# Memory attention: the third projection unit moves behind the next scores and the odd update in TensorE's order

### What is the reference?

```python
def step(carry, seg):
    mem, z = carry
    qq, kk, vv = seg
    sigma_q = jax.nn.elu(qq) + 1.0
    scores = jnp.einsum('bhsk,bhtk->bhst', qq, kk) / scale
    scores = jnp.where(causal_mask, scores, -jnp.inf)
    att_dot = jax.nn.softmax(scores, axis=-1) @ vv
    att_mem = sigma_q @ mem / (sigma_q @ z)
    sigma_k = jax.nn.elu(kk) + 1.0
    delta = vv - sigma_k @ mem / (sigma_k @ z)
    mem_new = mem + jnp.einsum('bhsk,bhsv->bhkv', sigma_k, delta)
    z_new = z + sigma_k.sum(axis=-2, keepdims=True).transpose(0, 1, 3, 2)
    att = beta * att_mem + (1.0 - beta) * att_dot
    out = att.reshape(Bsz, SEG, H * DV) @ Wo
    return ((mem_new, z_new), out)
```

### What does the change do?

In each pair PE issues the third projection unit (the values of the next half) behind the scores of the next pair and the odd segment's update, where it issued it ahead of both. Nothing else changes, and the other engines keep their order.

```diff
                 mm.then_inc(probs_turned.sem, 1)
                 if project:
                     project_out(x.q - 1, range(HEADS // 2, HEADS))
-                next_unit(2)
                 if x.has_next_pair:
                     score(x.n + 1, x.next_h, x.next_b, 1 - x.p)
                 update(x.n, ODD)
+                next_unit(2)
                 if x.has_next_pair:
                     turn_sigma(x.n + 1, x.next_h, x.next_b, 1 - x.p)
```

### Where does the old version spend its time?

The page is one execution under the profiler, slowest core; times in us unless marked ns, Lnnn a source line. Parts: engine busy times, 40 slices in busy tenths (PEclk is TensorE's granted clock), DMA queues, the critical chain, the costliest instruction groups (busy, mean ns, idle before and its releaser), DMA issues. The chain is left out here.

```text
span 1986.4 us, 36286 instructions
## 1 busy us (share of the span) xinstructions
PE 1723.4 (87%) x11248; PEld 1278.3 (64%) x11248; DVE 1302.0 (66%) x4080; ACT 1102.4 (55%) x2359; POOL 451.8 (23%) x758
## 2 busy tenths in 40 slices
PE   2999999999999999998389966798989999964997
PEld 2899988888989989997278854132322323234886
DVE  5777777777767777775724465887877878438233
ACT  3776776767766767774234532055556655642343
POOL 1222222222222222221022302211211212132232
PEclk9999999999999999999589977599989989977999
DMA  4000010000100000000400015600500400020000
GB/s 131 29 4 3 3 46 2 4 3 9 41 5 3 5 13 5 1 3 3 151 17 0 0 44 143 73 1 1 65 1 10 56 1 1 2 67 0 1 22 21
DMA packets 42437, 49.41 MB, mean 25 GB/s; under 512 B 7057, under 2 KB 35633, under 8 KB 42289
## 3 DMA queue, kind: packets, MB, share of 16 engines
q1 hardware_dynamic: 42288, 47.56, 10.6%
HBM read 36.85 MB, written 10.50 MB: 24 GB/s over the span
## 5 line engine op out<-in xcount | busy, mean ns | idle before, releaser
L1697 ACT ACTIVATE att_probs<-att_keyed_ps 128x1024 f32<-128x1024 f32 (+3 forms) x320 | 270.5, 895 | 238.6 <-PE att_keyed_ps L1645 237.9
L1630 PE MATMUL att_rows_ps<-stacks_k,stacks_q 96*128 96x512 bf16 (+3 forms) x640 | 243.9, 387 | 50.2 <-DVE att_maxima L1720 20.9
L1720 DVE TENSOR_REDUCE att_maxima<-att_rows_ps 128x1 f32<-128x512 f32 x384 | 250.5, 703 | 50.4 <-PE att_rows_ps L1630 48.1
L1630 PEld LDWEIGHTS att_rows_ps<-stacks_k,stacks_q 96*128 96x128 bf16 x640 | 62.7, 98 | 277.6 <-DVE att_maxima L1720 161.9
L840 POOL TENSOR_TENSOR mem_weighted_memory<-mem_from_memory,mem_beta 128x512 f32<-128x512 f32 x64 | 81.5, 1273 | 585.0 <-ACT mem_from_memory L1037 585.0
L1645 PE MATMUL att_keyed_ps<-stacks_q,stacks_k 99*128 99x512 bf16 (+3 forms) x640 | 173.3, 359 | 1.9 <-ACT att_probs L1697 1.2
L1037 ACT ACTIVATE mem_from_memory<-mem_read_ps,mem_inv_den 64x128 f32<-64x128 f32 x512 | 144.1, 356 | 42.0 <-DVE mem_inv_den L1136 39.1
L912 PE MATMUL mem_read_ps<-mem_memory,mem_sigma 128*128 128x129 f32 x1024 | 141.5, 280 | 22.3 <-DVE mem_memory L1157 16.2
L1661 PE MATMUL att_out_ps<-att_probs,att_v_ones 128*32 128x512 f32 (+3 forms) x1280 | 153.0, 551 | 7.6 <-POOL att_probs L1582 6.2
L521 POOL TENSOR_TENSOR ffn_hidden_lo<-ffn_hidden,ffn_hidden_hi 128x512 fp32r<-128x512 f32 x64 | 82.7, 1292 | 308.9 <-ACT ffn_hidden_hi L498 308.9
L922 PE MATMUL mem_update_ps<-mem_neg_delta,mem_sigma_k 64*128 64x128 f32 x1024 | 147.8, 285 | 3.3 <-DVE mem_neg_delta L1141 3.1
(11 more groups left out here) (252 smaller groups left out, 4490.7 us busy)
## 6 DMA issues: line engine op xcount, KB each, us to landing
stacks_q<-q_parts SPq DMA_DIRECT2D x18, 256.0 KB, 15.0
stacks_k<-k_parts SPq DMA_DIRECT2D x18, 256.0 KB, 16.8
q_parts<-qkv_parts SPq DMA_DIRECT2D x24, 128.0 KB
k_parts<-qkv_parts SPq DMA_DIRECT2D x8, 384.0 KB, 4.0
in_x<-L_attn_x SPq DMA_DIRECT2D x4, 512.0 KB, 5.9
raw_k<-L_attn_Wk SPq DMA_DIRECT2D x4, 512.0 KB, 5.1
raw_q<-L_attn_Wq SPq DMA_DIRECT2D x4, 512.0 KB, 5.8
raw_v<-L_attn_Wv SPq DMA_DIRECT2D x4, 512.0 KB, 6.5
```

The source lines that it names most:

```text
L1630: pe.matmul(rows_ps[:, h % 2, 0:width], q_stack[0:MAX_ROW, g % 2, c, h, r * P:(r + 1) * P], k_stack[0:MAX_ROW, g % 2, h, kc * CHUNK:kc * C ...
L1697: act.activation(probs[:, s % 2, hp, :, off:CHUNK], keyed_ps[:, hp, :, off:CHUNK], ACT.Exp).then_inc(exped, 1)
L1720: last = dve.reduce_max(to[:, kc + 1:kc + 2], ps, AX_X)
```

### What were the times without the change?

| what | before |
| --- | --- |
| time, median of 3 runs | 1988.95 us (1986.69 to 1991.97) |
| span of the profiled execution | 1986.4 us |
| PE busy | 1723.4 us (87%) |
| DVE busy | 1302.0 us (66%) |
| ACT (ScalarE) busy | 1102.4 us (55%) |
| from 50 to 900 us: PE / DVE / ACT busy | 817.23 / 616.50 / 598.10 us of 850 |
| granted clock of PE from 50 to 900 us | 0.99 |

### What did the forecast say?

TensorE was taken to set the pace. A loss of 0.35 us in each of 48 pairs, 17 us, plus part of up to 9 us of feedback, made 21 us: 2010 us predicted, range 1994 to 2029.

### What happened to the run time?

Slower: a run takes 0.83% more time than it did.

The changed kernel takes 2005.71 us (median of 4 runs, 2000.36 to 2007.22) against 1988.95 us: a ratio of 1.0083, with a 95% interval of 1.0065 to 1.0101. It is slower by about 17 us. Its profiled execution spans 2005.5 us against 1986.4.

The account below looks back on a forecast made before the run.

Parts of the forecast that it names:

- its one regular wait: TensorE ahead of the even read: waits 0.4 to 0.5 us for the updated memory, 13.4 us in all; would vanish.
- the later read: Next even read in pairs without output projection: starts near 430.9 where it started at 430.55.
- the new wait: TensorE ahead of the odd update: waits for VectorE's neg_delta 0.65 us, or 0.8 with the semaphore.
- the feedback: Where two pairs without output projection follow each other (32): neg_delta later by 0.2 to 0.3 us more, up to 9 us.
- From the update to the next even read: TensorE's stream there: update 1.08, unit 1.35, transposes of sigma 0.5 and weighted values 1.06 us.
- In the fourth pair nothing changes: Fourth pair of each quad: the output projection covers neg_delta, so no change there.
- the sum ahead of the feedback: New wait larger than the old one: +0.35 us a pair in 48 pairs without output projection, 17 us.
- The way to a faster time: Memory and neg_delta both come sooner, the 13.4 us of waits vanish: about 1975 us; faster by over 0.3% had chance 0.10.

### Why was the prediction right?

The main cause of the measured loss is this: TensorE used to run a projection unit of about 1.4 us while VectorE finished `neg_delta` of the odd segment (the operand that the update of the memory needs), and with the unit moved behind the update TensorE stands still for 0.88 us in each pair without output projection. The waits for `neg_delta` add up to 36.6 us between 150 and 900 us, against 13.4 us of waits for the memory that they replace. Two pairs of runs show it from both sides. With the update alone moved ahead of the unit the kernel took 2157.29 us, with the scores alone 1987.50, as before. And in the changed kernel with 1.1 us of VectorE's bookkeeping, the copy and the sum of the keys (0.94 of its stream), put behind `neg_delta` it took 1970.46 us, while the same edit in the kernel before left 1986.12.

Point by point:

- The prediction said that TensorE sets the pace and its one regular wait is that for the memory, and that this wait would vanish. It did: the memory is ready 1.37 us ahead of its read. The prediction's reason, the later read, is one part of it: counted from the odd read, the next even read starts 7.18 us later instead of 6.80. The larger part is that the memory is ready after 5.81 us instead of 6.56, which the last section traces to `neg_max`, VectorE's negated row maxima of the scores.
- It put the new wait at 0.8 us: 0.65 until `neg_delta` is there and 0.15 for the way over the semaphore. Measured: 0.88 us, of which 0.83 until `neg_delta` ends (435.34) and only 0.05 from there to the update (435.39). The semaphore was sized too large, and no row stood behind its 0.15; the feedback of the next point filled its place.
- It named a feedback of 0.2 to 0.3 us by which `neg_delta` itself comes later, and took only part of it. In the quad from 396.67 to 451.96 us it came in full: `neg_delta` starts 2.09 to 2.10 us after the odd read, against 1.86 to 1.92. In others it is smaller: in pairs 50 to 52 it is 2.00 to 2.02 against 1.86 to 2.00. The route was another than the one named. ScalarE's read-out of the memory waits for the denominators, not for its exponentials, in both kernels (0.61 us before, 0.16 after), and the denominators now start 1.43 us after the even read instead of 1.19. They stand behind VectorE's mix (attention and memory part added up), and the mix waits 1.75 us for the weighted values, which TensorE now issues right ahead of the even read. Most of these 0.24 us pass on over the read-out and the copy `att_hi` (4.44 us after the even read instead of 4.27) to `att_lo` and `neg_delta`, and TensorE's odd read comes 0.07 us sooner after the even one.
- From the update to the next even read 3.99 us were predicted and 3.91 measured: the weighted values took 0.90 for 1.06, the transposes of sigma 0.43 for 0.50, the unit 1.50 for 1.35. These errors and those of the two points above nearly cancel.
- "In the fourth pair nothing changes" was nearly so: 17.39 us became 17.30. The prediction had no term for the change of the group of heads.
- So 21 us against 17 is in part luck. Over the first 59 pairs the 40 without output projection and away from a change of group grew by 0.35 us on average, which is the sum ahead of the feedback; the 4 us added for the feedback did not show. The 14 pairs with output projection gave back 1.9 us in all, and the five others, at the changes of group, lost 4.2, neither of them foreseen.
- The way to a faster time, in which `neg_delta` comes earlier and the 13.4 us of waits vanish, did not come with this change. It is a real one: it took one more edit, on VectorE, and gave 1970 us.

### What carries over to other kernels?

Work that an engine does between the issue of a request and the use of its answer is cover. Before it is moved, take from the timeline when the answer is ready, and set it against the start that the operation behind the moved work would then have: here `neg_delta` at 3.0 us behind its read in the kernel before (3.2 in the changed one) against 2.3 us of TensorE's stream. An order that loses can be half of a gain: the early update freed slack for the memory, and it paid as soon as the producer put its bookkeeping behind the result that the other engine waits for. Neither half was worth anything alone.

### What did the runs show of the hardware?

A tiny VectorE instruction ended only with a large one of GpSimd beside it. `neg_max` reads and writes 4 values a partition. In the changed kernel its median is 170 ns, in the kernel before 903 ns, and with the scores alone moved 1176 ns. The kernel before, DVE and then POOL:

```profile
428.66 0.95 DVE L1166 TENSOR_SCALAR mem_neg_max<-mem_row_max 128x4 f32<-128x4 f32 x1
```

```profile
428.32 1.27 POOL L812 TENSOR_TENSOR mem_v_rest<-mem_v,mem_beta_rest 128x512 f32<-128x512 f32 x1
```

`neg_max` ends at 429.61, GpSimd's product of values and beta at 429.59. With the scores alone moved, VectorE and GpSimd:

```profile
427.42 1.28 DVE L1166 TENSOR_SCALAR mem_neg_max<-mem_row_max 128x4 f32<-128x4 f32 x1
```

```profile
427.41 1.26 POOL L812 TENSOR_TENSOR mem_v_rest<-mem_v,mem_beta_rest 128x512 f32<-128x512 f32 x1
```

Counted from the odd read, and in one pair of each, `neg_max` starts after 4.91 us in the kernel before, 4.58 with the scores moved and 4.99 in the kernel before with the bookkeeping moved, and ends after 5.86 to 5.87 us in all three, within 0.03 us of the product. The memory's update stands right behind it. So the earlier scores did not bring the memory sooner.

In the changed kernel the unit that makes the values comes late, and so does the product: it starts at 438.84 us, behind `neg_max` at 436.94. The memory is then ready 0.75 us sooner after the odd read, and VectorE's busy time is 39 us lower; the kernel is slower all the same, because TensorE now waits for `neg_delta`. The changed kernel with the bookkeeping moved, which took 1970.46 us, needs the freed time: its even read starts 6.42 us after the odd one, and before the memory was ready only after 6.56. The Trainium skill's page "SBUF — State Buffer", section "Who interferes with whom", says that VectorE and GpSimd share a pair of ports which whichever comes first holds for its whole instruction, and that a `tensor_scalar` can need it. These ends agree with that; no run here took GpSimd's product away to prove it.

TensorE's clock fell in a loop whose only stalls were short. With the update alone moved ahead of the unit, each pair without output projection has a stall of 1.53 us and mostly one of 0.8 to 1.1. In 22 of 41 such pairs the mean granted clock was 0.89, in the other 19 it was 1.00. In one of the low pairs the clock was 0.50 from 713 to 715 us, which is 1.2 GHz, and the pair took 16.19 us. In the pair ahead of it, with stalls of the same size, the clock stayed at 1.00, and it took 14.63: the low clock cost 1.56 us. In the changed kernel, with one stall of 0.88 us a pair, the clock stayed at 1.00 from 430 to 442 us. The page "TensorE: Matmul & The Clock Gate" of the Trainium skill, section "What's actually happening", knows exactly these two levels, 1.2 and 2.4 GHz, for an idle and a busy array; the 0.50 of this trace agrees.
